# A routed two-layer kernel whose end is rewritten: POOL unpaced, weights as a probability ratio, ScalarE's square root, and pieces that shrink

## The edit

It does five things.

1. **No pacing.** `after_a_tile` is gone; scatters and gathers wait only for their data (slots, stored expert tiles).
2. **The sum by ratio.** Layernorm doesn't change when its input is scaled, if epsilon is scaled by the square. The sum is now y1 + r y2, where r = exp(2 (second - first logit)) is already in `top[:, 1]`, and the epsilon of each token is 1e-5 times `total` squared (`eps_of`), `total` being the sum over the experts. ACT's multiplication of y1 (L916) and the reciprocal and product of `token_weights` (L1574, L1576) go.
3. **The root** is ACT's `Sqrt` and DVE's reciprocal, in place of POOL's power; no root stands between the gathers any more.
4. **Pieces** of 16, 16, 16, 8, 4, 2 and 2 tiles (`PIECES`) take the place of eight parts of 8: also for the sums, roots, shifts, results and stores. A piece is gathered y1 first, then y2.
5. **Less skew.** DVE makes piece i's shift right behind its own sum, and then adds piece i-1's result; ACT's order is Sqrt(i), normalize(i).

The core of the diff (blank lines and renamed semaphores left out):

```diff
+PIECES = [(c * CHUNK, CHUNK) for c in range(CHUNKS - 1)] + [(48, 8), (56, 4), (60, 2), (62, 2)]
...
-            for p in range(NORMS):
-                tiles = slice(p * PART, (p + 1) * PART)
-                sp.wait_ge(s_res, p + 1)
+            for i, (first, n) in enumerate(PIECES):
+                tiles = slice(first, first + n)
+                sp.wait_ge(s_res, i + 1)
                 sp.dma_start(out[:, tiles, :], hres[:, tiles, :]).then_inc(s_out, 16)
-            sp.wait_ge(s_out, 16 * NORMS)
+            sp.wait_ge(s_out, 16 * len(PIECES))
...
-            paced = [0]
-            def after_a_tile(last):
-                paced[0] += 1
-                pool.wait_ge(s_xT, min((paced[0] + 1) // 2, last))
-            def scatter(c, which=range(2 * CHUNK), last_tile=None):
+            def scatter(c, which=range(2 * CHUNK)):
                 pool.wait_ge(s_slots, c + 1)
                 if c == 0 and which[0] == 0:
                     pool.wait_ge(s_fill, 16 * SEGS)
                 for i in which:
                     k, t = i // CHUNK, c * CHUNK + i % CHUNK
-                    if last_tile is not None:
-                        after_a_tile(last_tile)
                     nc.gpsimd.indirect_dma_start(
                         out=z_sorted[c][:, :], out_offset=bass.IndirectOffsetOnAxis(ap=slot[:, k, t:t + 1], axis=0),
                         in_=ybuf[:, t, :], in_offset=None).then_inc(s_scat[c], 16)
-            def gather(p, k, at=0, n=PART, last_tile=None):
-                g = SEG_OF[p * PART // CHUNK]
-                if p * PART + at == SEGMENTS[g][0] * CHUNK and k == 0:
-                    for i in range(RING):
-                        pool.wait_ge(s_yt[i], 16 * ((FIRSTS[g] + XTS[g]) // RING))
-                for t in range(p * PART + at, p * PART + at + n):
-                    if last_tile is not None:
-                        after_a_tile(last_tile)
-                    nc.gpsimd.indirect_dma_start(
-                        out=y_of(k, t)[:, 0, :], out_offset=None, in_=y_sorted[g][:, :],
-                        in_offset=bass.IndirectOffsetOnAxis(ap=slot[:, k, t:t + 1], axis=0)).then_inc(s_gath[p], 16)
+            def gather(i):
+                first, n = PIECES[i]
+                g = SEG_OF[first // CHUNK]
+                if first == SEGMENTS[g][0] * CHUNK:
+                    for m in range(RING):
+                        pool.wait_ge(s_yt[m], 16 * ((FIRSTS[g] + XTS[g]) // RING))
+                for k in range(2):
+                    for t in range(first, first + n):
+                        nc.gpsimd.indirect_dma_start(
+                            out=y_of(k, t)[:, 0, :], out_offset=None, in_=y_sorted[g][:, :],
+                            in_offset=bass.IndirectOffsetOnAxis(ap=slot[:, k, t:t + 1], axis=0)).then_inc(s_gath[i], 16)
...
-                scatter(c, last_tile=FIRSTS[c])
-            for p in range(NORMS - 2):
-                for k in range(2):
-                    gather(p, k, last_tile=FIRSTS[SEGS - 1] + XTS[SEGS - 1])
-            for c in range(CHUNKS):
-                pool.wait_ge(s_scat[c], 16 * 2 * CHUNK)
-            def last_root(r):
-                root(done + r, rstd_part(r), var_part(r))
-            r = 0
-            for p in range(NORMS - 2, NORMS):
-                for k in range(2):
-                    for at_t in range(0, PART, 4):
-                        gather(p, k, at_t, 4)
-                        if r < NORMS - 2:
-                            last_root(r)
-                            r += 1
-            for r in range(NORMS - 2, NORMS):
-                last_root(r)
+                scatter(c)
+            for i, (first, n) in enumerate(PIECES):
+                if first == TILES - CHUNK:
+                    for c in range(CHUNKS):
+                        pool.wait_ge(s_scat[c], 16 * 2 * CHUNK)
+                gather(i)
...
-            for p in range(NORMS + 2):
-                if p < NORMS:
-                    if p == 0:
-                        act.wait_ge(s_weight, 2)
-                    act.wait_ge(s_gath[p], 16 * 2 * PART)
-                    for t in range(PART):
-                        y1 = y_of(0, p * PART, PART)[:, t, :]
-                        A(y1, y1, ACT.Copy, scale=weight[:, 0, p * PART + t:p * PART + t + 1]).then_inc(s_w1y, 1)
-                if p > 1:
-                    act.wait_ge(s_last_in, p - 1)
-                    for t in range(PART):
-                        y1 = y_of(0, (p - 2) * PART, PART)[:, t, :]
-                        A(y1, y1, ACT.Identity, scale=rstd_part(p - 2)[:, t:t + 1],
-                          bias=shift_part(p - 2)[:, t:t + 1]).then_inc(s_last, 1)
+            for i, (first, n) in enumerate(PIECES):
+                act.wait_ge(s_var, 2 * CHUNKS + i + 1)
+                A(all_tiles(rstd_of)[:, first:first + n], var[:, 0:n], ACT.Sqrt).then_inc(s_root, 1)
+                act.wait_ge(s_last_in, i + 1)
+                for t in range(first, first + n):
+                    y1 = y_of(0, t)[:, 0, :]
+                    A(y1, y1, ACT.Identity, scale=all_tiles(rstd_of)[:, t:t + 1],
+                      bias=all_tiles(shift_of)[:, t:t + 1]).then_inc(s_last, 1)
...
-            def token_weights():
+            def token_sums():
                 dve.wait_ge(s_lexp, 2)
                 st.done(V.tensor_reduce(total.unsqueeze(2), logits, AX.X, ALU.add))
                 st.after()
-                V.reciprocal(weight[:, 0, :], total).then_inc(s_weight, 1)
-                dve.wait_ge(s_weight, 1)
-                TT(weight[:, 1, :], weight[:, 0, :], top[:, 1, :], ALU.mult).then_inc(s_weight, 1)
+                st.done(STT(eps_of, total, EPS, total, ALU.mult, ALU.mult))
...
+            def weighted_sum(i):
+                first, n = PIECES[i]
+                mean_i = all_tiles(mean_of)[:, first:first + n]
+                dve.wait_ge(s_gath[i], 16 * 2 * n)
+                for t in range(first, first + n):
+                    y1, y2 = (y_of(k, t)[:, 0, :] for k in range(2))
+                    st.done(STT(y1, y2, top[:, 1, t:t + 1], y1, ALU.mult, ALU.add))
+                st.after()
+                for k in range(n):
+                    st.done(V.bn_stats(stats[:, k, :], y_of(0, first + k)[:, 0, :]))
+                st.after()
+                st.done(TT(mean_i, stats[:, 0:n, 1], stats[:, 0:n, 4], ALU.add))
+                st.done(TT(diff[:, 0:n], stats[:, 0:n, 1], stats[:, 0:n, 4], ALU.subtract))
+                st.done(TT(m2[:, 0:n], stats[:, 0:n, 2], stats[:, 0:n, 5], ALU.add))
+                st.after()
+                st.done(TS(mean_i, mean_i, 0.5, None, ALU.mult))
+                st.done(STT(diff[:, 0:n], diff[:, 0:n], 0.25, diff[:, 0:n], ALU.mult, ALU.mult))
+                st.done(STT(m2[:, 0:n], m2[:, 0:n], 1.0 / H, eps_of[:, first:first + n], ALU.mult, ALU.add))
+                st.after()
+                if i > 0:
+                    dve.wait_ge(s_root, i)
+                TT(var[:, 0:n], m2[:, 0:n], diff[:, 0:n], ALU.add).then_inc(s_var, 1)
+            def last_shift(i):
+                first, n = PIECES[i]
+                rstd_i, mean_i, shift_i = (all_tiles(buf)[:, first:first + n] for buf in (rstd_of, mean_of, shift_of))
+                dve.wait_ge(s_root, i + 1)
+                st.done(V.reciprocal(rstd_i, rstd_i))
+                st.after()
+                STT(shift_i, mean_i, -1.0, rstd_i, ALU.mult, ALU.mult).then_inc(s_last_in, 1)
+            def result(i):
+                first, n = PIECES[i]
+                tiles = slice(first, first + n)
+                dve.wait_ge(s_last, first + n)
+                TT(hres[:, tiles, :], y_of(0, first, n), hres[:, tiles, :], ALU.add).then_inc(s_res, 1)
+            for i in range(len(PIECES)):
+                weighted_sum(i)
+                last_shift(i)
+                if i > 0:
+                    result(i - 1)
+            result(len(PIECES) - 1)
```

More of the change, by code:

```diff
@@ L60 @@
 WORK_SLOTS = 8
+PIECES = [(c * CHUNK, CHUNK) for c in range(CHUNKS - 1)] + [(48, 8), (56, 4), (60, 2), (62, 2)]
+assert sum(n for _, n in PIECES) == TILES
 WEIGHT_STEPS = (19, 20, 22)
@@ L340, in build @@
         s_scat = [sem(f"scattered{c}") for c in range(CHUNKS)]
-        s_gath = [sem(f"gathered{p}") for p in range(NORMS)]
+        s_gath = [sem(f"gathered{i}") for i in range(len(PIECES))]
         s_xt = [sem(f"x_tile_loaded{k}") for k in range(RING)]
```

39 lines of the change are left out of this document (7 added, 32 removed).

## The program it belongs to

```python
def _L0_ffn_ref(hidden_states, w1, w2, router_w):
    x = hidden_states.reshape(-1, H)
    gating = x @ router_w.T
    probs = jax.nn.softmax(gating.astype(jnp.float32), axis=-1)
    topk_weights, selected_experts = jax.lax.top_k(probs, TOPK)      # TOPK = 2
    out = jnp.zeros_like(x)
    for e in range(E):                                               # E = 8
        ew = jnp.sum(topk_weights * (selected_experts == e), axis=-1, keepdims=True)
        h = x @ w1[e].T
        gate = jax.nn.silu(h[:, :I])
        y = h[:, I:] * gate @ w2[e].T
        out = out + y * ew
    return out.reshape(orig_shape)

x = x + _layernorm(_L0_attn_ref(_layernorm(x), ...))
x = x + _layernorm(_L0_ffn_ref(_layernorm(x), ...))                  # eps = 1e-5, over the 128 channels
```

## The kernel as it stood

| | |
|---|---|
| median of 3 timed runs | 1039.69 us (1039.56 to 1178.92) |
| the profiled execution's own time | 1034.42 us |
| its span, first to last instruction | 1032.6 us |
| busy share PE / DVE / ACT / POOL | 67% / 72% / 56% / 54% |
| granted clock of PE, mean | 0.852 |

### One profiled run, no edit

The page is one execution under the profiler, slowest core; times in us unless marked ns, Lnnn a source line. Parts: engine busy times, 40 slices in busy tenths (PEclk is TensorE's granted clock), DMA queues, the critical chain, the costliest instruction groups (busy, mean ns, idle before and its releaser), DMA issues.

```text
span 1032.6 us, 25421 instructions
## 1 busy us (share of the span) xinstructions
PE 689.0 (67%) x8355; PEld 594.1 (58%) x8356; DVE 746.7 (72%) x1806; ACT 574.8 (56%) x1249; POOL 553.6 (54%) x759
## 2 busy tenths in 40 slices
PE   0029438697677958789487888736999999990000
PEld 0018338675676738767386666635888898880000
DVE  8987866779675885759767599844778777773563
ACT  7627961069401792028700488824888888872544
POOL 2113314346441573415543277876777777777883
PEclk9999759899797988979798898557999999995555
DMA  7905699990999819995499400113555555542232
GB/s 282 397 0 161 201 386 388 330 385 4 312 387 324 303 48 358 384 329 205 140 361 403 176 1 1 62 52 118 163 165 168 167 161 168 163 143 56 79 97 74
DMA packets 123814, 209.13 MB, mean 203 GB/s; under 512 B 18892, under 2 KB 45784, under 8 KB 123096
## 3 DMA queue, kind: packets, MB, share of 16 engines
q1 hardware_dynamic: 115544, 191.28, 52.6%
q0 software_dynamic: 8192, 16.79, 5.6%
HBM read 168.97 MB, written 39.06 MB: 201 GB/s over the span
## 4 chain that ended last, share of the span: by engine, by line
POOL 30%; PE 28%; issue 26%; DVE 9%; ACT 4%; DMA 2%; POOLq 1%; SPq 0%; ACTq 0%; DVEq 0%
PE bank L1117 12%; POOL zbuf L561 7%; POOL toep L627 6%; PE bank L1132 6%; POOL rstd_of L550 6%; PE bank L970 3%; POOL z_sorted L613 3%; PE bank L948 2%; PE bank L1084 2%; POOL sums L541 1%; DMA toep<-kernels_dram 1%; POOL rstd_of L528 1%; POOL mean_of L546 1%; POOL m L548 1%; POOL shift_of L552 1%
## 5 line engine op out<-in xcount | busy, mean ns | idle before, releaser
L970 PE MATMUL bank<-zbuf,toep 128*128 128x128 f16 (+3 forms) x3328 | 145.4, 206 | 93.5 <-DVE zbuf L1327 72.2
L970 PEld LDWEIGHTS bank<-zbuf,toep 128*128 128x128 f16 x3328 | 142.0, 102 | 97.6 <-issue 50.6
L561 POOL TENSOR_TENSOR zbuf<-zbuf,w_cur 128x256 f32<-128x256 f32 x120 | 90.4, 755 | 141.2 <-DVE zbuf L1391 141.2
L613 POOL DMA_INDIRECT z_sorted<-toep x128 | 131.1, 1024 | 43.5 <-issue 35.3
L1117 PE MATMUL bank<-toep 128*128 128x256 f16 x1152 | 144.0, 275 | 3.1 <-issue 0.9
L1391 DVE TENSOR_REDUCE zbuf<-bank 128x256 f32<-128x512 f32 x128 | 86.9, 687 | 72.0 <-PE bank L970 72.0
L1005 PE MATMUL bank<-wo_cur,glu_work 128*128 128x256 f32 x512 | 135.6, 410 | 2.5 <-ACT glu_work L785 2.2
L785 ACT ACTIVATE glu_work<-bank,unscale_cur 128x512 f32<-128x512 f32 x64 | 42.7, 668 | 164.7 <-PE bank L992 164.6
L1117 PEld LDWEIGHTS bank<-toep 128*128 x1152 | 111.1, 99 | 22.3 <-issue 9.3
L1005 PEld LDWEIGHTS bank<-wo_cur,glu_work 128*128 128x128 f32 x512 | 97.2, 200 | 43.7 <-issue 17.8
L528 POOL TENSOR_TENSOR rstd_of<-var,neg_half 128x16 f32<-128x16 f32 (+1 forms) x16 | 37.6, 2352 | 106.8 <-DVE var L1187 106.6
(11 more groups left out here) (241 smaller groups left out, 1527.2 us busy)
## 6 DMA issues: line engine op xcount, KB each, us to landing
toep<-kernels_dram SPq DMA_DIRECT2D x104, 1024.0 KB, 14.0
glu_work<-kernels_dram SPq DMA_DIRECT2D x16, 1024.0 KB, 14.1
z_sorted<-ln_tmp SPq DMA_DIRECT2D x4, 3072.0 KB, 23.8
toep<-z_sorted SPq DMA_DIRECT2D x96, 128.0 KB
y_sorted<-toep SPq DMA_DIRECT2D x96, 128.0 KB
toep_last<-kernels_dram SPq DMA_DIRECT2D x8, 1024.0 KB, 14.2
hres<-in_x SPq DMA_DIRECT2D x1, 4096.0 KB, 13.0
toep<-in_x SPq DMA_DIRECT2D x1, 4096.0 KB, 23.9
```

The source lines that it names most:

```text
L561: G.tensor_tensor(y, y, w, ALU.mult).then_inc(s_yw, 1)
L613: nc.gpsimd.indirect_dma_start(out=z_sorted[c][:, :], out_offset=bass.IndirectOffsetOnAxis(ap=slot[:, k, t:t + 1], axis=0), in_=ybuf[:, t, ...
L970: last = MM(dst[:, d * (B // 4):, :], toep_slot(g)[:, c, d * P:(d + 1) * P, k], z_conv[:, 0:QUADS - d * (B // 4), g * GROUP + c].rearrange ...
```

## Expected

POOL's stream of indirect DMAs, then the last piece's work, was taken to bound the kernel; 4.6 + 15.2 - 6.2 + 11.4 + 0.2 = 25.2 us off 1039.7 gave 1014.5 us, range 1008 to 1021.

## Measured

Run time went down by 2.4%.

The changed kernel takes 1014.07 us (median of 4 runs, 1009.58 to 1015.09) against 1039.86 us before (median of 4): a ratio of 0.9755, 95% interval 0.9721 to 0.9789. The forecast was 1014.5 with a range of 1008 to 1021. That the median hit it to half a microsecond is partly luck, as the traces show. One of the four runs of before, 1178.92 us, was disturbed and is not in the ratio.

The account below looks back on a forecast made before the run.

Parts of the forecast that it names:

- What bounds the kernel: At the end: POOL issues indirect DMAs every 1.25 us; the kernel ends at its last gather plus the last piece's work.
- Pacing: At the first paced scatter, 705.83 us: POOL's one true wait, for PE's transposes; removing it gains 4.6 us.
- Roots: On POOL between the last 28 gathers: six of 1.68 us, 10.1 of the 15.2 us there that the change removes.
- Additions between the gathers: On DVE: two-SBUF-input additions hold a gather's start until they end; the new ones cost 6.2 us, between 3.6 and 9.2.
- Tail: From the last gather to the last addition: 16.9 us before, 5.5 after, so 11.4 us shorter.
- Exit: From the last addition to the span's end: a last store of 128 KB, not 512 KB, saves 0.2 us.
- no hold by the additions: Rival, gathers at the end: additions delay none, POOL gains 6.2 us more, time 1008.3 us; chance 0.09.
- DVE as the bound: Rival, last pieces: DVE needs 1 to 3 us per piece more than counted; 1017.5 to 1020.5 us, chance 0.11.
- 0.7 us of cover: At piece 5: DVE finishes earlier work at 993.2 us, 0.7 us before that piece's gathers land at 993.9.
- Slower: Rival, expert phase: unpaced scatters delay tile loads, 44 us more over 96 tiles, end at 1058 us; chance 0.03.
- The signs: In the changed profile: 0.30 us scatter wait, three gathers over 2 us, last gather ending 994 to 1001, one table load.

Follow-up runs that it names:

- the one with PE's ring: Changed kernel with pieces of 8 seven times, then 4, 2, 2; PE copies residual and, behind it, y2 of the eights into PSUM: 1030.42 us.
- six dummy roots: Changed kernel with six unused powers of 128x8 put back on POOL among the last 32 gathers: 1023.76 us.
- the trains split: Changed kernel with the 16 sums of a wide piece made in two groups of 8, statistics of the first 8 between them: 1011.16 us.
- parts-of-8 run: Changed kernel with eight pieces of 8 tiles in place of 16, 16, 16, 8, 4, 2 and 2: 1012.40 us.
- the one with the residual in PSUM: Changed kernel in which PE copies each piece's residual into PSUM, so DVE's additions have one input in SBUF and one in PSUM: 1011.58 us.

## Review

### Why the prediction was right, point by point

- **What bounds the kernel** (POOL's program, then what is left for the last piece): right. DVE waits for gathers at pieces 2, 3, 4 and 6, and in all runs but the one with PE's ring the last addition ends 5.6 to 6.0 us behind the last gather (11.5 with a last piece of 8).
- **Pacing, 4.6 us**: right, 4.57 in the trace, and 4.88 of idle again when the pacing is put back. The three scatters (704.08 to 706.61) that now start ahead of PE's first transposition at 707.15 took nothing back.
- **Roots, about 10 of the 15.2 us**: right; six dummy roots cost 9.4.
- **Additions between the gathers**: the mechanism was right, the size not. Put at 6.2 (3.6 to 9.2), they took 0.94 + 0.94 + 1.27 + 0.86 = 4.0. I took the middle of a random start; but DVE and POOL are in step, and two of the three wide additions began 0.00 to 0.01 us after a gather had, so that the next came 1.24 later, near the least harmful place. The trains set that step: a held gather ends 0.83 us behind the train (964.88, 965.71), the next start follows 0.30 later and a third one 3.75 after that, at 969.76, which is when DVE, 4.88 behind its train, begins the addition. The same distances stand at 944.82 and 949.70. With the trains split the additions cost 5.2. So the missing term made this one smaller.
- **Sums**: the term that was missing. The prediction put the trains at nothing without naming them. In the trace of before there are trains of 8, and no gather was held for more than 0.18 us under one (1.12 us at 937.34). Trains of 16 held one gather each, 1.89 + 1.63 + 1.64 = 5.2 us. The step that failed is the one that let "holds an indirect DMA's start until it ends" apply to additions only, though the sums too have two inputs in SBUF. Holds of 9.0 in place of 6.2, 0.4 us more ahead of 930 us and some 0.2 that I can't place make the stretch 300.9 in place of 297.6.
- **Tail**: right, 5.6 for 5.5. The parts-of-8 run has 11.5, so the small last pieces are worth 5.9 of the 11.2. The other 5.3 go with ACT's multiplication, on the chain from 1012.70 to 1015.61 before, and with shift and result no longer lagging by two parts; no run takes these two apart.
- **Exit**: put at 0.2, measured 2.1 between these two traces. It ranges from 2.1 to 3.8 over the experiments whose last store is of 128 KB, and is 3.0 with 512 KB, so the store's size doesn't settle it. By the rows of DMA issues a store of 512 KB lands after 2.6 us and one of 128 KB after 1.7, which is 0.9 of the 2.1. The rest stays open.
- **Why the median still hit**: by the trace the change is worth 23.5 us, not 25.2, the stretch giving 3.4 us less and the exit 1.9 more than counted; the profiled execution of before was 5.3 us quicker than the timed ones, and taking the difference off their median carried its own error of a few microseconds.
- **Rivals**: no hold by the additions is refuted by the run that leaves them out (3.8 us less of holds) and, without changing DVE's work, by the one with the residual in PSUM (3.1 us less, and none under an addition). The inference in the Trainium skill ("SBUF — State Buffer", Who interferes with whom) that a `tensor_tensor` with two SBUF inputs doesn't hold up descriptor generation therefore doesn't carry over to these indirect DMAs; its rule beside it, that such an instruction contends with what GpSimd reads from SBUF, fits the rows under the additions (1.89 us with both inputs in SBUF, 0.94 with one in PSUM). An indirect DMA reads its offsets from SBUF (`slot`); that this read is what is held is argued, not shown. DVE as the bound didn't come, but it was nearer than counted. At piece 5, where I had 0.7 us of cover, DVE was 1.0 late: the gathers landed at 999.4 and its sums began at 1000.37. One cause is in piece 4: its last two gathers took 5.6 us (989.44, of which 1.3 are its hold) and 3.7 us (991.97) from issue to landing where the next four took 2.4 to 2.6, and the sums had to wait until 995.67. The 1024 KB store of piece 2, issued at 990.87 and 4.0 us long, was under way then; that it slowed the gathers is argued, not shown. DVE was back in time for piece 6, where it waited 1.77 us.
- **Slower**: did not come. From PE's first transposition to ACT's last copy the expert tiles take 225.0 us (707.15 to 932.15), and 224.7 before (704.36 to 929.04), though the scatters run 4.6 us ahead.
- **The signs**: the unpaced scatter, one table load where the expert tiles end (932.2) and 5.6 us from the last gather to the last addition came as written. Three did not to the letter: two of the three gathers under additions of 128x2048 took 1.89 us and only one over 2 (2.22); DVE waited for gathers at pieces 3, 4 and 6 but not at 5; and the last gather ended at 1003.76, outside 994 to 1001, which is 1000.9 without the later start.

### What to carry to other kernels

When one engine only issues and everything waits for it, count its instructions and their pitch first, and then look for those that take longer than the others: what DVE does while they start tells the reason. A DVE instruction with both inputs in SBUF delays a GpSimd indirect DMA that starts under it, and an unbroken train of them can; keep them short near such a stream, or take one input from PSUM if PE is idle, and write PE's copies in the order in which they are needed. Two choices in one line (wide first pieces, small last ones) can cancel: try them apart.

### What the runs showed of the hardware that was not expected

- A gather that starts under an addition with both inputs in SBUF loses the rest of that addition less about 0.13 us. Of 34 such cases in before, the changed kernel and the experiments 28 fit it to 0.01 us (0.42 us in with 0.80 left: 0.67 lost; 0.88 in with 0.34 left: 0.20; 1.24 in with 1.07 left: 0.94). The other six lost 0.05 to 0.06 more, and all six stand right behind a root on POOL, where a gather takes 1.01 us without any hold. The seven that started up to 0.12 us before the addition, or with it, lost nothing.
- With one input in PSUM nothing is lost: of 23 gathers that started under such additions and 19 under trains of 8 sums with y2 in PSUM none took over 0.96 us.
- Under a train of sums with both inputs in SBUF (a pitch of 0.27 us) a gather loses either up to 0.2 us or the whole rest of the train, less the same 0.13. All 13 that started 2.2 us or more into a train with over 1 us left were held to its end, and so were four of the five that started 1.73 us in; of 67 that started earlier, two (both in the run with split trains, 0.97 and 1.04 us in). What decides between the two outcomes is not settled: of those at 1.73 us, with the same place within a single sum, one passed.
- The part ahead of the changed code, the same in all kernels, took 699.4 to 709.1 us in the twelve profiled executions. A difference of under 1% between two kernels can't be read from spans here; stretches within the traces tell it.
